# Edge marks and the projection of queries, keys and values in one block

## The edit

The two blocks become one. The marks' loads and stores are issued from ScalarE's queue, the weights and chunks from SyncE's. VectorE computes the bases, folds the weights, and then adds the bias chunk by chunk, with one piece of the marks behind the additions of each of the first 13 chunks, whose loop steps are written out (15 of them, `peel=13`). The fills of `den` and `acc` go to ScalarE, the fill of `penalty` to GpSimd. The four products that spread the bases over the partitions now use banks 4 to 7 and stand on TensorE between the weight products and the first chunk. Several small buffers lie in the scratch part of `acc`.

```diff
-def prepare(nc, mem, dst_tiles, next_tiles, dst_flat, prev_flat, next_flat, first_dst, batch_last):
+def prepare_and_project(nc, mem, dst_tiles, next_tiles, dst_flat, prev_flat, next_flat, first_dst, batch_last,
+                        xT, W_in, b_in, Wq, bq, Wk, bk, Wv, bv):
     with ExitStack() as ctx:
         sem = semaphores(nc, ctx, "p_")
         tmp = sb_in(nc, ctx, "prep_i", [P, 5, TILES], I32)
         f = mem.acc[:, 0:4 * TILES].rearrange("p (r t) -> p r t", r=4)
+        crossed = mem.acc[0:HEADS, 4 * TILES:6 * TILES].rearrange("p (r t) -> p r t", r=2)
+        base = mem.acc[0:1, 6 * TILES:7 * TILES]
+        span = mem.acc[0:1, 7 * TILES:7 * TILES + BATCHES]
+        tight = mem.acc[0:1, 7 * TILES + BATCHES:7 * TILES + 2 * BATCHES]
...
+        spare = 7 * TILES + 2 * BATCHES
+        pair_end, pair_ok = mem.acc[0:1, spare:spare + CHECKED], mem.acc[0:1, spare + CHECKED:spare + 2 * CHECKED]
+        bias_in_wide, w_in = (mem.acc[:, spare + i * P:spare + (i + 1) * P] for i in (1, 2))
         ends = sb_in(nc, ctx, "prep_ends", [HEADS, 2, TILES], I32)
-        crossed = mem.acc[0:HEADS, 4 * TILES:6 * TILES].rearrange("p (r t) -> p r t", r=2)
+        first = ends[0:1, 1, :]
...
+        @block.scalar
+        def _(act):
+            act.dma_start(ends[:, 1, :], first_dst.to_broadcast([HEADS, TILES])).then_inc(rows_loaded, 16)
+            act.dma_start(last[:, :], batch_last).then_inc(rows_loaded, 16)
+            for i, src in enumerate((dst_tiles, next_tiles, dst_flat, prev_flat, next_flat)):
+                act.dma_start(tmp[:, i, :], src).then_inc(loaded, 16)
+            act.dma_start(ends[:, 0, :], dst_tiles[P - 1:P, :].to_broadcast([HEADS, TILES])).then_inc(ends_loaded, 16)
+            act.wait_ge(ones_ready, 1)
+            nc.scalar.activation(mem.den[:, :], mem.ones[0:HEADS + 1, 0:1].to_broadcast([HEADS + 1, NP]), ACT.Copy, scale=0.0)
+            act.wait_ge(base_ready, 1)
+            act.dma_start(mem.base_row, base).then_inc(base_stored, 16)
+            act.wait_ge(base_stored, 16)
+            act.dma_start(base_flat[:, :], mem.base_row.rearrange("o (p c) -> (o p) c", p=P)).then_inc(base_flat_loaded, 16)
+            act.wait_ge(pens_ready, 3)
+            for i, dst in enumerate((mem.start_neg, mem.end_neg, mem.start_pos)):
+                act.dma_start(dst.rearrange("o (p c) -> (o p) c", p=P), pen[:, i, :]).then_inc(stored, 16)
+            act.wait_ge(rel_out_ready, 1)
+            act.dma_start(mem.rel_flat.rearrange("o (p c) -> (o p) c", p=P), rel_out[:, :]).then_inc(stored, 16)
+            act.wait_ge(step, 15)
+            act.wait_ge(bc_ready, 4)
+            nc.scalar.activation(mem.acc[:, :], mem.ones[:, 0:1].to_broadcast([P, NP]), ACT.Copy, scale=0.0)
+            act.wait_ge(stored, 64)
...
+            nc.gpsimd.memset(mem.short_ok[:, :], 0)
+            nc.gpsimd.memset(mem.penalty[:, :, :], -BIG).then_inc(pads_ready, 1)
...
             pe.wait_ge(w_loaded, 128)
-            nc.tensor.transpose(mem.bank[0][:, 0:D], w_in[:, :], mem.ident[:, :]).then_inc(w_inT_ps, 1)
+            pe.wait_ge(ident_ready, 1)
+            nc.tensor.transpose(mem.bank[0][:, 0:D], w_in, mem.ident[:, :]).then_inc(w_inT_ps, 1)
             pe.wait_ge(scaled, 2)
             pe.wait_ge(wide_ready, 1)
             pe.wait_ge(w_inT_ready, 1)
             nc.tensor.matmul(mem.bank[1][:, 0:3 * D], w_inT[:, :], w_qkv[:, :], start=True, stop=True)
-            nc.tensor.matmul(mem.bank[2][:, 0:3 * D], bias_in_wide[:, :], w_qkv[:, :], start=True, stop=True).then_inc(w_all_ps, 1)
+            nc.tensor.matmul(mem.bank[2][:, 0:3 * D], bias_in_wide, w_qkv[:, :], start=True, stop=True).then_inc(w_all_ps, 1)
+            pe.wait_ge(ones_ready, 1)
+            pe.wait_ge(base_ready, 1)
+            for c in range(4):
+                nc.tensor.matmul(mem.bank[4 + c][:, 0:quarter], mem.ones[0:1, :], base[:, c * quarter:(c + 1) * quarter],
+                                 start=True, stop=True).then_inc(bc_ready, 1)
             pe.wait_ge(w_all_ready, 2)
...
+            by_batch = lambda row: row.rearrange("o (b t) -> o b t", t=8)
+            firsts = by_batch(first)
+            batch_first = firsts[:, :, 0:1]
+            dve.wait_ge(rows_loaded, 32)
+            nc.vector.tensor_tensor(span, last[:, :], batch_first.rearrange("o b t -> o (b t)"), ALU.subtract).then_inc(step, 1)
+            nc.vector.tensor_tensor(by_batch(base), batch_first.to_broadcast([1, BATCHES, 8]), firsts, ALU.subtract).then_inc(step, 1)
+            dve.wait_ge(step, 2)
+            nc.vector.tensor_scalar(tight, span, float(P), None, ALU.is_lt).then_inc(step, 1)
+            dve.wait_ge(step, 3)
+            nc.vector.tensor_tensor(by_batch(base), by_batch(base), tight.unsqueeze(2).to_broadcast([1, BATCHES, 8]),
+                                    ALU.mult).then_inc(step, 1)
...
+            dve.wait_ge(ones_ready, 1)
             nc.vector.tensor_scalar(w_qkv[:, 0:D], w_qkv[:, 0:D], DH ** -0.5, None, ALU.mult).then_inc(scaled, 1)
             nc.vector.tensor_scalar(bias_qkv[:, 0:D], bias_qkv[:, 0:D], DH ** -0.5, None, ALU.mult).then_inc(scaled, 1)
-            nc.vector.tensor_scalar(bias_in_wide[:, :], mem.ones[:, :], bias_in[:, 0:1], None, ALU.mult).then_inc(wide_ready, 1)
+            nc.vector.tensor_scalar(bias_in_wide, mem.ones[:, :], bias_in[:, 0:1], None, ALU.mult).then_inc(wide_ready, 1)
             dve.wait_ge(w_inT_ps, 1)
             nc.vector.tensor_copy(w_inT[:, :], mem.bank[0][:, 0:D]).then_inc(w_inT_ready, 1)
+            dve.wait_ge(base_ready, 1)
+            nc.vector.tensor_copy(mem.base[:, :], base)
+            dve.wait_ge(pair_ends_ready, 1)
+            nc.vector.tensor_tensor(pair_ok, first[:, 8 * PAIR_DONE::32], pair_end, ALU.is_ge).then_inc(step, 1)
+            dve.wait_ge(step, 5)
+            nc.vector.tensor_reduce(mem.regular[:, :], pair_ok, AX.X, ALU.min)
...
+            def mark_edges(s):
+                if s == 0:
+                    dve.wait_ge(loaded, 80)
+                    nc.vector.tensor_tensor(f[:, 2, :], tmp[:, 2, :], tmp[:, 3, :], ALU.not_equal).then_inc(step, 1)
+                if s == 1:
+                    nc.vector.tensor_tensor(f[:, 3, :], tmp[:, 2, :], tmp[:, 4, :], ALU.not_equal).then_inc(step, 1)
+                if s == 2:
+                    dve.wait_ge(step, 7)
+                    nc.vector.tensor_scalar(pen[:, 0, :], f[:, 2, :], -BIG, None, ALU.mult).then_inc(pens_ready, 1)
+                    nc.vector.tensor_scalar(pen[:, 1, :], f[:, 3, :], -BIG, None, ALU.mult).then_inc(pens_ready, 1)
+                if s == 3:
+                    nc.vector.tensor_scalar(pen[:, 2, :], f[:, 2, :], BIG, None, ALU.mult).then_inc(pens_ready, 1)
+                if s == 4:
+                    nc.vector.tensor_tensor(f[:, 1, :], tmp[:, 0, :], tmp[:, 1, :], ALU.not_equal).then_inc(step, 1)
+                if s == 5:
+                    dve.wait_ge(bc_ready, 4)
+                    for c in range(4):
+                        cols = slice(c * quarter, (c + 1) * quarter)
+                        nc.vector.tensor_tensor(f[:, 0, cols], tmp[:, 0, cols], mem.bank[4 + c][:, 0:quarter],
+                                                ALU.subtract).then_inc(step, 1)
+                if s == 6:
+                    dve.wait_ge(step, 12)
+                    nc.vector.tensor_copy(mem.rel[:, :], f[:, 0, :])
+                if s == 7:
+                    dve.wait_ge(pens_ready, 3)
+                    nc.vector.scalar_tensor_tensor(f[:, 2, :], f[:, 0, :], 1.0, f[:, 1, :], ALU.add, ALU.mult).then_inc(step, 1)
+                if s == 8:
+                    dve.wait_ge(step, 13)
+                    nc.vector.tensor_scalar(mem.rel_end[:, :], f[:, 2, :], -1.0, None, ALU.add).then_inc(step, 1)
+                if s == 9:
+                    dve.wait_ge(base_flat_loaded, 16)
+                    nc.vector.tensor_tensor(rel_out[:, :].rearrange("p (t e) -> p t e", e=P), tmp[:, 2, :].rearrange("p (t e) -> p t e", e=P),
+                                            base_flat[:, :].unsqueeze(2).to_broadcast([P, TILES // P, P]), ALU.subtract).then_inc(rel_out_ready, 1)
+                if s == 10:
+                    dve.wait_ge(ends_loaded, 16)
+                    nc.vector.memset(crossed[:, 0, 0:1], 1.0)
+                    nc.vector.memset(crossed[:, 1, TILES - 1:TILES], 1.0)
+                    nc.vector.tensor_tensor(crossed[:, 0, 1:TILES], ends[:, 0, 0:TILES - 1], ends[:, 0, 1:TILES], ALU.not_equal).then_inc(crossed_ready, 1)
+                if s == 11:
+                    nc.vector.tensor_tensor(crossed[:, 1, 0:TILES - 1], ends[:, 1, 0:TILES - 1], ends[:, 1, 1:TILES], ALU.not_equal).then_inc(crossed_ready, 1)
+                if s == 12:
+                    dve.wait_ge(crossed_ready, 2)
+                    dve.wait_ge(pads_ready, 1)
+                    nc.vector.tensor_scalar(mem.penalty[:, :, 0:8], crossed[:, 0, :].rearrange("h (b k) -> h b k", k=8), -BIG, None, ALU.mult)
```

(83 more changed lines are left out.)

## The program it belongs to

```python
h = X @ W_in + b_in
q = (h @ Wq + bq).reshape(N, DH, NH) * DH ** (-0.5)
k = (h @ Wk + bk).reshape(N, DH, NH)
v = (h @ Wv + bv).reshape(N, DH, NH)
score = jnp.einsum('edh,edh->eh', q[rows], k[cols])
m = jax.ops.segment_max(score, rows, num_segments=N)
...
```

## The kernel as it stood

| | |
|---|---|
| time, median of 3 runs | 10574.16 us (10571.42 to 10574.8) |
| profiled execution, its own time / its span | 10592.18 us / 10590.4 us |
| VectorE busy over the span | 5936.0 us (56%) |
| GpSimd busy over the span | 7687.7 us (73%) |
| ScalarE busy over the span | 1831.2 us (17%) |
| window 20 to 60 us: TensorE busy / VectorE busy | 2.63 us / 33.16 us |

### Profiler output for the unedited kernel

The page is one execution under the profiler, slowest core; times in us unless marked ns, Lnnn a source line. Parts: engine busy times, 40 slices in busy tenths (PEclk is TensorE's granted clock), DMA queues, the critical chain, the costliest instruction groups (busy, mean ns, idle before and its releaser), DMA issues. The chain is left out here.

```text
span 10590.4 us, 140652 instructions
## 1 busy us (share of the span) xinstructions
PE 6963.2 (66%) x27547; PEld 5124.8 (48%) x27548; DVE 5936.0 (56%) x15588; ACT 1831.2 (17%) x4286; POOL 7687.7 (73%) x8067
## 2 busy tenths in 40 slices
PE   5777777755655666656666665666666656666665
PEld 3666666643434444445555555444444434444443
DVE  6777777774465444457777776333333334444444
ACT  1333333333333333311111111000000000000000
POOL 3777777736777777767777775777777767777776
PEclk8888888865555555567777777555555555555555
DMA  5555555543334333333333332222222222222222
GB/s 180 142 142 142 142 143 142 142 134 88 106 83 112 95 93 92 92 80 91 91 92 92 92 92 74 60 63 62 63 63 62 63 58 65 67 65 67 66 65 65
DMA packets 848935, 986.72 MB, mean 93 GB/s; under 512 B 365626, under 2 KB 612502, under 8 KB 848553
## 3 DMA queue, kind: packets, MB, share of 16 engines
q0 software_dynamic: 284416, 637.53, 22.7%
q1 hardware_dynamic: 497497, 313.61, 10.8%
q10 hardware_dynamic: 66640, 32.13, 1.1%
HBM read 886.30 MB, written 63.62 MB: 90 GB/s over the span
## 5 line engine op out<-in xcount | busy, mean ns | idle before, releaser
L436 POOL DMA_INDIRECT c_rows<-rows,idx x3152 | 2982.5, 946 | 1044.9 <-issue 904.4
L1454 PE MATMUL bank<-c_onehot,c_rows 128*128 128x128 f32 x6304 | 2471.7, 496 | 1404.9 <-DMA c_rows<-rows,idx 1263.2
L1414 DVE TENSOR_TENSOR acc<-acc,bank 128x128 f32 x4816 | 1389.8, 289 | 3341.2 <-PE bank L1454 2826.3
L1454 PEld LDWEIGHTS bank<-c_onehot,c_rows 128*128 128x128 f32 x6304 | 1577.0, 311 | 2307.2 <-DMA c_rows<-rows,idx 1783.8
L436 POOL DMA_INDIRECT w_rows<-rows,idx x1664 | 1614.8, 970 | 667.9 <-issue 505.4
L436 POOL DMA_INDIRECT kv<-kv_rows,idx x1664 | 1576.9, 948 | 657.5 <-issue 496.4
L436 POOL DMA_INDIRECT m_rows<-rows,idx x1576 | 1501.4, 953 | 506.7 <-issue 468.6
L1454 PE MATMUL bank<-w_onehot,w_scaled 128*128 128x128 f32 x3328 | 1268.3, 494 | 845.7 <-ACT w_scaled L1430 784.0
L1454 PEld LDWEIGHTS bank<-w_onehot,w_scaled 128*128 128x128 f32 x3328 | 825.3, 310 | 1291.1 <-ACT w_scaled L1430 1115.5
L1430 ACT ACTIVATE w_scaled<-w_rows,w_weight 128x128 f32<-128x128 f32 x1664 | 663.1, 401 | 1423.6 <-DMA w_rows<-rows,idx 1062.2
L1555 PE MATMUL bank<-ident,m_rows 128*128 128x128 f32 x1576 | 436.8, 331 | 596.2 <-DMA m_rows<-rows,idx 588.1
(11 more groups left out here) (275 smaller groups left out, 6897.2 us busy)
## 6 DMA issues: line engine op xcount, KB each, us to landing
rel_wide<-rel_flat SPq DMA_DIRECT2D x208, 256.0 KB
w_a<-in_attr SPq DMA_DIRECT2D x208, 256.0 KB
m_resets<-short_start_pos SPq DMA_DIRECT2D x197, 256.0 KB
c_rows<-rows,idx POOLq DMA_INDIRECT x3152, 2.5
kv<-kv_rows,idx POOLq DMA_INDIRECT x1664
w_rows<-rows,idx POOLq DMA_INDIRECT x1664, 2.5
m_rows<-rows,idx POOLq DMA_INDIRECT x1576, 2.5
q_win<-q_rows SPq DMA_DIRECT2D x208, 64.0 KB
```

Source lines behind the costliest of these rows:

```text
L436: pool.indirect_dma_start(ring[:, slot, :], None, table, bass.IndirectOffsetOnAxis(ap=mem.idx[:, slot:slot + 1], axis=0)).then_inc(gathers ...
L1414: nc.vector.tensor_tensor(window, window, mem.bank[bank][:, k % 4 * P:(k % 4 + 1) * P], ALU.add).then_inc(added, 1)
L1454: nc.tensor.matmul(mem.bank[bank][:, k % 4 * P:(k % 4 + 1) * P], source, onehot[:, m % 2, k, :], start=True, stop=True).then_inc(sums_read ...
```

## Forecast, written ahead of the run

VectorE was to bind the first 13 chunks, the DMA pace the other 20: last addition at 25 + 47 + 52 = 124 us instead of 156.15, saving about 31 us; 10543 us expected, between 10529 and 10560.

## Measured

About level: a run takes 0.31% less time than it did.

| kernel | median us (runs) | ratio to before (95% interval) | attention starts, us of the span | time less that start |
|---|---|---|---|---|
| before | 10575.38 (9) | | 160.66 | 10414.7 |
| after | 10543.07 (9) | 0.9969 (0.996 to 0.9977) | 126.56 | 10416.5 |

The change makes the kernel 32.3 us (0.31%) faster. "Attention starts" is the first issue of SyncE behind the last barrier, in the profiled execution. It comes 34.10 us earlier, and the median less that start is the same within 2 us, so the gain is made ahead of the attention. The profiled execution of before took 10592.18 us, 12 us more than the slowest of the nine timed runs beside the change; that is why the spans (10590.4 and 10540.8 us) differ by 49.6 us and the medians by 32.3. The spans are not used for the size of the gain.

The account below looks back on a forecast made before the run.

Parts of the forecast that it names:

- nothing before the attention overlaps with it: Stretch before the attention: nothing there overlaps with the attention, so every microsecond by which 156.15 moves is one of the kernel.
- the first chunk's product starts near 25: Front of the merged block: 13.1 us weight fetch, 5.88 base products and 6 sharing put the first product near 25, not 70.
- the sharing: Weight fetch at the front: weights share the DMA engines with the five index tables, an estimated 6 us.
- the 13 chunks with marks take 47 us, bound by VectorE: First 13 chunks: about 22 us of marks plus 13 times 1.85 us of additions, 46 to 47 us, above 34 at DMA pace.
- The marks' stores did fit: First 13 chunks: the marks' stores fit into the slack that VectorE's binding leaves the DMA.
- the last 20 chunks take 52 us at the DMA pace: The 20 chunks behind those with marks: they take 52 us as before, at the DMA pace.
- the fills on ScalarE take about 11 us each, off VectorE's chain: Fills moved to ScalarE: about 11 us each, estimated from VectorE's row, and they leave VectorE's chain.
- The way to the slower side: Whole kernel: instruction stalls, weights behind tables and lost rhythm use up the gain, near 10600 us; slower by over 0.2%: 0.04.

## Looking back

### Why the prediction was right

**The main cause.** The kernel ends 32.3 us earlier (10575.38 to 10543.07 us) because the attention starts at 126.56 us instead of 160.66. The stretch before it was a chain of VectorE with fills in it (constants written over a buffer) and with the marks (tables of where runs of edges begin and end), followed by a projection whose 33 chunks run at the pace of the DMA engines. Of the 34.1 us, 20.2 come from fills taken off VectorE and off its way: with the three fills moved and the two blocks left apart, the attention started at 140.42 and the kernel took 10555.81 us. Another 5.8 come from making one block, in which the weights are fetched from the start: with all marks ahead of the first addition, it started at 134.67 (10551.05 us). The last 8.1 come from laying the marks between the additions of the first 13 chunks, partly in time that VectorE had to spare at the DMA pace. The shares hold for this order of steps: put back in the merged kernel, the fills cost 17.4 us and not 20.2.

**That nothing before the attention overlaps with it, so that every microsecond counts once: held.** The time less the start of the attention is 10414.7 us before and 10416.5 after.

**That the first chunk's product starts near 25: it came at 29.03, and this is the step that missed.** The prediction added 13.1 us from the end of the former block's work (56.68) to the first product (69.81), 5.88 for the four products on TensorE that spread the bases over the partitions, and 6 for weights that share the DMA engines with the five tables. The mis-sized term is the sharing. From the issue of the first weight to the first use, before took 6.95 us (57.38 to 64.33) and after 18.6 us (0.79 to 19.39): 11.6 us more, not 6. From the fold to the first product the change took 9.64 us against 5.48 before, 4.2 more and not 5.88, as the products of the bases (5.91 us) ran partly beside the fold. With the tables' loads held back until the weights had landed, the weights took 7.4 us, and the product came at 19.87.

What the sharing looks like stands in the changed kernel's DMA queues (packets, MB, busy share) from 8 to 16 us, ScalarE's with the tables first, then SyncE's with the weights:

```profile
q10 hardware_dynamic: 510, 3.06, 92.1%
q1 hardware_dynamic: 511, 0.24, 10.1%
```

The two queues got the same number of packets, but a packet of the tables is more than ten times as large, so the small weights went at the pace of the large tables. The Trainium skill, page "DMA: Bandwidth & Descriptors", section "Queues, rings and completion order", has each engine take turns between the queues that have work, a packet at a time. By that rule the trace agrees, with 510 packets against 511.

**That the 13 chunks with marks take 47 us, bound by VectorE: 44.1 (29.03 to 73.10).** The mechanism held: VectorE was busy 19.10 of 20 us between 40 and 60 us. The prediction's 47 was 22 for the marks and 24.05 for the additions, rounded up. The additions came to 21.4 us: in ten of the 13 chunks the three additions took 1.48 us and not 1.85, as they stood in line behind a mark instead of waiting for TensorE, in two 1.78, and in the first 3.05. VectorE waited 1.75 us for the first of them and 0.60 once later, which leaves 20.3 us for the marks. The marks' stores did fit, but only just: the DMA share was 0.95 there, and TensorE waited 2.9 us once for a chunk of x.

**That the last 20 chunks take 52 us at the DMA pace: 49.2, or 2.46 each** on average. The first three went through in 5.32 us (73.10 to 78.42), as their x had been loaded while the marks ran, and the other 17 took 2.58 us each. The two smaller terms together, 5.7 us short, outweighed the 4 us at the front, so the last addition was at 122.30 and not at 124.

**The forecast of 10543 us against 10543.07 is closer than its terms: luck.** One term was 4 us too small and two were 5.7 too large together. The sum moved the last addition by 32 us (156.15 to 124), was written as about 31, and was taken off a median of 10574.16 that over nine runs became 10575.38. Measured, the last addition moved by 33.85 us, the attention's start by 34.10 and the median by 32.3.

**That the fills on ScalarE take about 11 us each, off VectorE's chain: 10.76 and 10.77.** The additions went on beside the second one, from 73.21 on. With all three fills put back on VectorE and GpSimd in the merged block, the attention started at 143.95 (10563.06 us), 17.4 us later.

**The way to the slower side occurred in one part of three.** The prediction's strongest argument for a slower kernel had VectorE's longer written-out steps stall for instructions, weights wait behind the tables, and later stages lose their rhythm. The weights did wait, 11.6 us. Of the other two nothing shows: VectorE was busy 19.10 of 20 us in its written-out steps, the DMA engines ran at 310 GB/s after them as before, and the time behind the attention's start stayed the same within 2 us.

### What to carry to other kernels

Where a stage runs at the DMA pace, whatever is in series ahead of it is worth laying into the slack of its engines, but in pieces that the buffers between the engines bridge: marks of 1 to 2 us between additions made TensorE wait for VectorE about 1 us at most at a time, while a fill of 13.2 us made it wait 12.35. Look first for fills and other work that needs no particular engine; moving three of them, without any merging, gave 20 of 34 us. And when a bulk load joins a small one that gates the start, order them: holding back the tables until the weights had landed brought the attention 8 us further forward.

### What the runs showed that was not expected

**A fill on GpSimd held one instruction of VectorE, not its neighbours.** The timeline of the kernel before:

```profile
1.95 10.65 POOL L246 MEMSET den<- 9x12672 f32 x1
...
3.15 1.87 DVE L265 TENSOR_TENSOR prep_base<-prep_first 1x1664 f32<-1x1664 int32 x1
...
5.06 7.65 DVE L267 TENSOR_SCALAR prep_tight<-prep_span 1x208 f32<-1x208 f32 x1
...
12.75 1.88 DVE L270 TENSOR_TENSOR prep_base<-prep_base,prep_tight 1x1664 f32<-1x1664 f32 x1
...
22.61 1.02 DVE L287 TENSOR_SCALAR prep_pen<-acc 128x1664 bf16<-128x1664 f32 x1
```

The operation with one source ends at 12.71, just behind the fill (12.60). With den filled by ScalarE it takes 0.26 us:

```profile
5.95 0.26 DVE L333 TENSOR_SCALAR acc<-acc 1x208 f32<-1x208 f32 x1
```

With the den fill back on GpSimd it took 6.79 us, ending again at 12.71. The two-source operation at 3.15 ran beside the fill at its usual 1.87 us. The Trainium skill, page "SBUF — State Buffer", section "SBUF: two separate sides", says that VectorE and GpSimd share a pair of ports as an exclusive lock, which a VectorE operation in a two-port mode needs, and one with two SBUF inputs only against a GpSimd operation that reads SBUF. The trace agrees, with 7.65 us against 1.87, if the one-source operation ran in such a mode. No row tells the mode; a one-source operation over 1664 elements took 1.02 us (at 22.61) where a two-source one took 1.87.

**The gap ahead of a long fill of VectorE seems to belong to it.** The acc fill shows 10.62 us with an idle gap of 2.71 ahead, and 2.59 where it stood among additions; the pad fill 3.00 with 0.67. With the gap that is 13.33 us for 12672 elements and 3.67 for 3536, 1.05 and 1.04 ns per element; without it the two would be 0.84 and 0.85. With the fill moved, the end of the block came 13.32 us nearer to the last mark, so the gap went too. That the gap is part of the fill is my reading of these numbers and was not tested.

**TensorE worked slowly behind long waits.** Windows of the kernel with the marks ahead of the first addition (us, PE, PEld, DVE, ACT, POOL busy, PEclk, which is the granted clock of TensorE, DMA share, GB/s); TensorE stood for 17.25 us, up to 46.86:

```profile
28.00:30.00 2.00, 1.60 (x3) 0.33 (x1) 1.97 (x3) 0.00 (x0) 0.00 (x0) 0.50 0.00 0
34.00:46.00 12.00, 0.00 (x0) 0.00 (x0) 11.90 (x12) 0.00 (x0) 0.00 (x0) 0.50 0.19 76
46.00:50.00 4.00, 3.14 (x5) 1.85 (x6) 2.40 (x6) 3.72 (x1) 0.00 (x0) 0.50 0.34 110
52.00:60.00 8.00, 6.40 (x19) 3.26 (x18) 5.02 (x10) 5.04 (x1) 0.00 (x0) 1.00 0.95 286
```

The granted clock was at the lower of its two levels (0.50, 1.2 GHz) from 34 us on, while TensorE stood, and for some 4 us after it worked again, and back at 1.00 once it had worked on. VectorE waited for TensorE there, with the DMA share at 0.34, so this may have cost time; how much was not separated. With the fills put back the window from 80 to 100 us, around 12.35 us of waiting, read 0.66. A wait alone doesn't explain the clock: it was at 0.50 from 28 to 30 us already, with TensorE still at work. And the kernel before, in which TensorE stood for 41.71 us, reads 1.00 there and behind it, while the weight loads of its first products (PEld) follow each other 0.64 us apart, where six later ones take 1.59 us in all:

```profile
24.00:64.00 40.00, 0.00 (x0) 0.00 (x0) 29.20 (x18) 0.00 (x0) 0.00 (x0) 1.00 0.16 58
64.00:74.00 10.00, 7.55 (x12) 3.72 (x13) 3.40 (x12) 0.00 (x0) 0.00 (x0) 1.00 0.11 42
...
70.62 0.34 PEld L383 LDWEIGHTS bank<-w_all,x_in 128*128 128x128 f32 x1 [0.30 <-issue]
71.26 0.34 PEld L383 LDWEIGHTS bank<-w_all,x_in 128*128 128x128 f32 x1 [0.30 <-issue]
...
78.89 1.59 PEld L383 LDWEIGHTS bank<-w_all,x_in 128*128 128x128 f32 x6 [1.47 <-DVE qkv L414]
```

So the first products behind the wait ran at about half the later pace there too, and the 1.00 of these windows doesn't fit it. Why is open. In the change the first products, from 29.03, were as slow.
